# Two weight loads moved from SyncE's queue to ScalarE's queue in a gated cross-attention block

**Profile.** The page is one execution under the profiler, slowest core; times in us unless marked ns, Lnnn a source line. Parts: engine busy times, 40 slices in busy tenths (PEclk is TensorE's granted clock), DMA queues, the critical chain, the costliest instruction groups (busy, mean ns, idle before and its releaser), DMA issues.

```text
span 653.3 us, 10816 instructions
## 1 busy us (share of the span) xinstructions
PE 605.5 (93%) x3471; PEld 283.7 (43%) x3472; DVE 469.3 (72%) x736; ACT 386.5 (59%) x532; POOL 178.4 (27%) x196
## 2 busy tenths in 40 slices
PE   5999999999999997999999899999899944899995
PEld 3454454333332522433442243352233423699995
DVE  1788899868888688689869589967878864233332
ACT  1477988776667376567556666637566311466652
POOL 0988997000000063020025102006202022022222
PEclk9999999999999998999999799999799965999999
DMA  8700000000000000005000001200003996333220
GB/s 223 253 2 0 2 1 2 1 17 16 17 2 18 9 8 17 2 35 181 9 16 16 0 16 76 69 0 0 0 0 105 340 326 262 105 105 102 81 87 22
DMA packets 25416, 41.54 MB, mean 64 GB/s; under 512 B 3077, under 2 KB 11494, under 8 KB 25256
## 3 DMA queue, kind: packets, MB, share of 16 engines
q1 hardware_dynamic: 21646, 34.60, 16.6%
q0 software_dynamic: 2384, 6.31, 2.7%
q10 hardware_dynamic: 1354, 0.23, 0.2%
HBM read 20.89 MB, written 18.02 MB: 60 GB/s over the span
## 4 chain that ended last, share of the span: by engine, by line
PE 86%; DVE 5%; issue 3%; ACT 2%; DMA 2%; POOL 1%; POOLq 0%; DVEq 0%; ACTq 0%; SPq 0%
PE bank L794 30%; PE pairbank L780 22%; PE bank L982 6%; PE pairbank L991 6%; PE bank L812 3%; PE pairbank L726 3%; PE pairbank L727 3%; PE bank L805 2%; PE pairbank L736 2%; PE pairbank L737 2%; PE bank L752 2%; PE bank L834 1%; ACT region L591 1%; DMA q_later<-in_ctx 1%; PE bank L825 1%
## 5 line engine op out<-in xcount | busy, mean ns | idle before, releaser
L591 ACT ACTIVATE region<-pairbank,key_bias,sim_scale 128x1024 f32<-128x1024 f32 (+1 forms) x208 | 240.6, 1200 | 137.1 <-PE pairbank L780 135.4
L1191 DVE TENSOR_TENSOR region<-region 128x1024 f32<-128x1024 f32 (+1 forms) x176 | 219.7, 1248 | 44.0 <-ACT region L591 37.7
L794 PE MATMUL bank<-region,v 128*64 128x512 f32 (+1 forms) x832 | 205.9, 616 | 0.1
L780 PE MATMUL pairbank<-q_now,kT 64*128 64x512 f16 (+1 forms) x1248 | 157.2, 383 | 8.9 <-ACT region L591 8.8
L780 PEld LDWEIGHTS pairbank<-q_now,kT 64*128 64x128 f16 (+1 forms) x1248 | 52.6, 95 | 131.0 <-ACT region L591 64.8
L794 PEld LDWEIGHTS bank<-region,v 128*64 128x64 f32 (+1 forms) x832 | 51.2, 138 | 106.0 <-issue 105.7
L496 POOL TENSOR_TENSOR st_w<-st_w,minus_half 128x4 f32<-128x4 f32 x4 | 4.1, 1033 | 222.5 <-DVE st_w L1231 222.5
L1196 DVE RECIPROCAL region<-bank 128x512 f32<-128x512 f32 x15 | 50.2, 3350 | 0.0
L515 POOL DMA_INDIRECT tokens_by_expert<-rows,slot_i x16 | 17.6, 1100 | 107.2 <-DVE rows L1294 73.0
L982 PE MATMUL bank<-region 128*128 128x128 f32 x368 | 45.0, 275 | 1.2 <-DVE region L1413 0.6
L982 PEld LDWEIGHTS bank<-region 128*128 128x128 f32 x368 | 44.5, 192 | 2.7 <-issue 1.6
(11 more groups left out here) (215 smaller groups left out, 733.1 us busy)
## 6 DMA issues: line engine op xcount, KB each, us to landing
tokens_by_expert<-empty_rows SPq DMA_DIRECT2D x8, 1285.0 KB, 16.5
region<-tokens_by_expert SPq DMA_DIRECT2D x23, 257.0 KB, 2.7
q_now<-q_later SPq DMA_DIRECT2D x12, 256.0 KB, 2.2
rows<-in_x SPq DMA_DIRECT2D x4, 512.0 KB, 9.8
w_first<-in_L_ffn_W SPq DMA_DIRECT2D x1, 2048.0 KB, 13.1
q_later<-in_L_ffn_W SPq DMA_DIRECT2D x1, 2048.0 KB, 7.4
kT<-in_L_ffn_W SPq DMA_DIRECT2D x2, 1024.0 KB, 14.7
q_later<-in_L_ffn_W SPq DMA_DIRECT2D x1, 1024.0 KB, 5.0
```

Of the source, the lines that this page charges most:

```text
L591: act.activation(probs[k % NP][0:r, :], pairbank[k % 2][0:r, :], ACT.Exp, bias=key_bias[0:r, kt:kt + 1], scale=sim_scale[0:r, :]).then_inc ...
L780: last = pe.matmul(pairbank[k % 2][0:r, i * QB:(i + 1) * QB], kT[channels, pair, of_key, kt * P:kt * P + r], q_now[channels, 2 * pair + of ...
L794: last = pe.matmul(bank[pair % 2][i * D:(i + 1) * D, :], v[0:r, kt, h * D:(h + 1) * D], probs[k % NP][0:r, i * QB:(i + 1) * QB], start=(kt ...
L1191: dve.tensor_tensor(acc[0:r, :], acc[0:r, :], probs[k % NP][0:r, :], ALU.add).then_inc(psum_added, 1)
```

**Timings so far.**

| what | value |
|---|---|
| median of 3 runs | 656.05 us (654.91 to 659.74) |
| profiled execution | 655.23 us, its span 653.3 us |
| mean granted TensorE clock | 0.961 |
| TensorE matmul busy | 605.5 us, 93% |
| VectorE busy | 469.3 us, 72% |
| ScalarE busy | 386.5 us, 59% |
| GpSimd busy | 178.4 us, 27% |
| chain that ended last | TensorE 86%, VectorE 5%, DMA 2% |

**Computes.**

```python
def attention(x, context):            # 8 heads of 64
    x = stable_layernorm(x, g_norm)
    q = x @ Wq
    k, v = split(context @ Wkv)       # Wkv: 192 x 1024
    k, v = null_kv in front of k, v   # 1602 keys
    q, k = l2norm(q) * q_scale, l2norm(k) * k_scale
    attn = softmax(where(mask, q @ k.T * 8, -big))
    return stable_layernorm((attn @ v) @ Wo, g_out)

x = x + tanh(g_xattn) * attention(layernorm(x), ctx_768)
x = x + tanh(g_ffn) * routed_ffn(layernorm(x))   # best of 8 experts per token
```

**Patch.** The two loads of Wkv leave SyncE's program, where they stood behind the first context load, and become the first two instructions of ScalarE's program, ahead of its eleven small loads. Sizes, targets and semaphores stay as they were.

```diff
@@ block.sync
             load_ctx(0)
-            sp.dma_start(wkv1, Wkv[0:P, :]).then_inc(in_wkv1, 16)
-            sp.dma_start(wkv2[0:C2, :], Wkv[P:CC, :]).then_inc(in_wkv2, 16)
-
             sp.dma_start(wkv2[C2:C2 + 1, 0:INNER].rearrange("a (h d) -> a h d", h=H),
@@ block.scalar
+            act.dma_start(wkv1, Wkv[0:P, :]).then_inc(in_wkv1, 16)
+            act.dma_start(wkv2[0:C2, :], Wkv[P:CC, :]).then_inc(in_wkv2, 16)
             act.dma_start(scale_q[:, :], row_to_all(q_scale, D)).then_inc(in_qs, 16)
             act.dma_start(scale_k[:, :], row_to_all(k_scale, D)).then_inc(in_ks, 16)
```

**Outcome.** The kernel after takes 653.42 us (median of 22 runs, 650.98 to 657.93) where the kernel before takes 655.95 us (22 runs, 652.99 to 659.75).

The account below looks back on a forecast made before the run. The prediction took the first context load and then TensorE's fixed warm-up, ending at 10.75 us, to bound the start. Its terms, -0.1 + 0.5 us, gave +0.4 us; it predicted 656.2 us, range 654.0 to 659.0 us.

Parts of the forecast that it names:

- TensorE is held first by the first context load, then by a warm-up of fixed length: First 11 us: context load from 0.77 to 6.97 us, two transposes, twelve warm-up products until 10.75 us, projection at 10.85 us.
- the warm-up still ends at 10.75 us, so at most 0.1 us is won: Start of TensorE's first K/V projection: earlier Wkv can win at most 10.85 - 10.75 = 0.1 us.
- a loss of 0.5 us on top: First context load: competing with Wkv, it may land 0.5 us later, sliding transposes, warm-up and projection by as much.
- Wkv's landing: Second Wkv load: needs 9.0 us, landing at 10.8 us before; the change issues it at about 1.3 us, some 0.5 us earlier.
- ScalarE's longer issuing: ScalarE issues about 1.1 us longer before its table load; hidden, as its first activation waits for TensorE until 15.11 us.
- VectorE's later scale rows: Scale rows some 3 us later; VectorE's second copy pair ends near 13 us, hidden before the first projection ends at about 15.1 us.
- the change stays within 1%: Whole kernel: within 1% given 0.95, faster by over 1% 0.02, slower by over 1% 0.03.
- The forecast's own sum of +0.4 us: Whole kernel: -0.1 us won plus 0.5 us lost gives +0.4 us, or 0.1%.

**Why the prediction was wrong.**

The kernel after is faster by 0.4%, 2.5 us, where 0.1% slower was forecast. The main cause, measured: both loads that hold TensorE's first projection land sooner. The first context load lands at 5.53 and 5.70 us in two traces of the kernel after, and at 6.97 and 6.77 us in two of the kernel before; the second half of Wkv lands at 6.9 and 7.1 us instead of 10.8 and 10.5 us. The first projection therefore starts 1.3 us earlier in the mean of two traces (9.4 against 10.7 us). That is about half of the 2.5 us. The context load gains because Wkv no longer follows it on its queue, Wkv because it now stands ahead of the two scale rows: with Wkv on ScalarE's queue but behind these rows, the kernel was no faster than before. Executions with the same mean granted clock, 0.961, fit it: the median of 14 of the kernel after is 654.02 us, and that of 8 of the kernel before, timed with a later experiment, is 655.74 us, 1.7 us more.

Point by point:

- That TensorE is held first by the first context load, then by a warm-up of fixed length, with Wkv landing just as the warm-up ends, was right. Both ends lay within 0.1 us of each other, so only a change to both could help, and this one changed both.
- The step that failed: "the warm-up still ends at 10.75 us, so at most 0.1 us is won", with a loss of 0.5 us on top because Wkv would compete with the first context load. The warm-up's end was taken as fixed, but it hangs on that load, which came 1.4 us sooner (1.1 us in the second pair of traces), not 0.5 us later. The forecast reckoned only with competition between queues and not with what stands behind a load on its own queue. In the kernel before, 53 rows of Wkv had started by 5 us while at least 44 of the 256 rows of the context load ahead of them had not. With SyncE holding back Wkv and all that follows it until the context had landed, the load landed at 4.38 us instead of 6.97 us. With Wkv third and fourth on ScalarE's queue, behind the two scale rows, it landed at 5.0 and 4.9 us, so for this load leaving SyncE's queue was enough. It was not the only way: with Wkv left where it was and ScalarE's loads held back instead, it landed at about 3.3 us.
- Wkv's landing was moved by its issue time alone, to about 10.3 us (1.3 + 9.0). First on its queue it took 5.6 us from issue instead of 9.0 us. What decides here is whether the scale rows (in one run all of ScalarE's small loads) come first, and not the queue. Behind them on ScalarE's queue Wkv took 7.6 and 8.2 us and landed at 9.8 and 10.5 us; in its old place on SyncE's queue, with ScalarE's loads held back, it took 4.8 us. The gain hangs on it: with Wkv behind the scale rows TensorE waited 1.24 us for it in one trace and 1.90 us in another, and that kernel was no faster than the one before (656.69 us, ratio 1.0013, 0.9991 to 1.0034).
- That ScalarE's longer issuing and VectorE's later scale rows would be hidden was right, though ScalarE's table load moved from 6.75 to 10.04 us and not by 1.1 us. VectorE waited 2.46 us for the rows, and its copies ended at 10.93 us (about 13 us was forecast), ahead of the end of the first projection at about 13.2 us.
- That the change stays within 1% was right; the range began 0.6 us too high. The forecast's own sum of +0.4 us, put on the 656.05 us of the kernel before, gives 656.45 us and not 656.2 us; that changes nothing here.

The Trainium skill, page "DMA: Bandwidth & Descriptors", section "Issuing engines are not separate DMA queues", says that issuing on several engines only saves the sequencer's time to issue, because all transfers run on the same 16 DMA engines. By that rule the change would win no more than earlier issues give, some 0.5 us for Wkv. For the rate this case agrees: with Wkv on ScalarE's queue but behind the scale rows, the DMA engines moved 104 instead of 86 GB/s from 2 to 4 us and nothing was won; the 305 GB/s of the kernel after go with Wkv standing ahead of those rows. For the landing of a single load the measurement decides against it: in that same run the first context load, issued at 0.77 us as before, landed 2.0 us sooner.

What stays open: the remaining half of the 2.5 us. Around 51 us, where the last context tile leaves TensorE, the kernel after was 1.9 us ahead in one pair of traces and 0.45 us in the other, because TensorE's change from the slow to the fast rate comes at a different point in each execution. Behind that point the two executions of the kernel before took 600.9 and 603.4 us, those of the kernel after 600.8 and 601.1 us, with the granted clock falling to 0.66 or only to 0.83 near 260 us. Of the 22 executions of the kernel after 7 had a mean granted clock above 0.961 and 1 below it; of 16 of the kernel before, timed with a later experiment, 3 and 5. Whether the earlier start brings that about was not tried. No run pushed only the two scale rows back with Wkv left on SyncE's queue. Nor do the traces tell why Wkv's packets get ahead of an earlier load on the same queue.

**What to carry to other kernels.**

When the first work waits for a small load, look at what stands behind it on its queue and what is issued beside it in the first microseconds: a load can be late while the DMA engines are mostly idle. Take all the loads that the first wait needs together, for freeing one leaves the wait to the next: the context load at 5.0 us brought no measurable gain with Wkv at 9.8 us. Put such loads ahead of small ones that are needed later, here the two scale rows. And before you call a fixed stretch of work the limit, ask what starts it.

**What the runs showed of the hardware.**

Wkv behind the first context load on SyncE's queue and ScalarE's small loads beside it slow it together: 6.97 us to land with both, 4.38 us with Wkv and all behind it held back, about 3.3 us with ScalarE's loads held back.

While the two scale rows, 64 KB in packets of 256 bytes, stood first on ScalarE's queue, the DMA engines moved 86 to 133 GB/s from 2 to 4 us, in five traces of three kernels; with Wkv first there, or nothing before 3.3 us, they moved 290 to 312 GB/s, in three traces of two kernels.

TensorE ran at half rate at the start in every trace: its twelve warm-up products took 0.21 us each, where transposes of the same size later took 0.11 us. Where a pair of 128x512 products fell whole into that stretch it took 1.71 us, and 0.86 us later, while the granted clock of these stretches is given as 1.00. The change came at a different point in two traces of one kernel: the first pair took 1.64 and 1.10 us before. The Trainium skill, page "TensorE: Matmul & The Clock Gate", section "What's actually happening", says that the number of slow products at the start varies from run to run of one kernel; these traces agree. An earlier start of TensorE is worth less than its length while it falls into the slow stretch: starting the projection 3.06 us earlier brought the next one 1.39 us forward, with ScalarE's loads held back.
